# A graph kernel: home borders moved by 20 nodes, two pieces' bf16 parts made on GpSimd, the last sums and the results reordered

**Profiler page.** One profiled execution on the slowest core, in us unless ns is written; L12 is line 12 of the kernel. 1 busy time (PEld: TensorE's weight loads), 2 busy tenths in 40 slices (PEclk: granted clock), 3 DMA queues, 4 the chain that ended last, 5 costly groups with the idle time before them and its releaser, 6 DMA issues.

```text
span 1180.3 us, 44703 instructions
## 1 busy us (share of the span) xinstructions
PE 1001.7 (85%) x18400; PEld 944.4 (80%) x18408; DVE 901.2 (76%) x3301; ACT 708.3 (60%) x1300; POOL 786.9 (67%) x817
## 2 busy tenths in 40 slices
PE   2676545999996995799999999969699999899996
PEld 2575434999996995799999999969699899899554
DVE  7788867887885785488788988859488888677645
ACT  2540003778774774477777777757477777677451
POOL 4777777777777777777777777777777777730000
PEclk9756566999999998799999999989899999999998
DMA  7381102313221321131222332141212111120691
GB/s 225 105 294 23 33 16 59 83 50 85 65 63 36 100 61 37 49 83 51 75 57 51 95 76 51 43 104 45 47 39 39 36 33 30 29 38 2 256 261 30
DMA packets 152434, 87.21 MB, mean 74 GB/s; under 512 B 87257, under 2 KB 149411, under 8 KB 151840
## 3 DMA queue, kind: packets, MB, share of 16 engines
q1 hardware_dynamic: 120228, 70.15, 21.2%
q0 software_dynamic: 25792, 13.26, 4.9%
q10 hardware_dynamic: 6204, 0.86, 0.5%
HBM read 39.88 MB, written 44.31 MB: 71 GB/s over the span
## 4 chain that ended last, share of the span: by engine, by line
POOL 50%; issue 17%; PE 17%; DVE 11%; ACT 2%; DMA 2%; SPq 1%; ACTq 0%; POOLq 0%; DVEq 0%
POOL placed L601 50%; PE bank L1463 3%; PE bank L1233 2%; PE bank L1282 2%; DVE picked L859 2%; PE bank L1337 1%; PE bank L1341 1%; PE bank L1339 1%; PE bank L1318 1%; DMA dst_n<-in_dst_dram 1%; DVE hot L1031 1%; PE bank L1368 1%; PE bank L1374 1%; PE bank L1413 1%; PE bank L1427 1%
## 5 line engine op out<-in xcount | busy, mean ns | idle before, releaser
L601 POOL DMA_INDIRECT placed<-rows,places x759 | 737.0, 971 | 231.2 <-issue 230.6
L1031 DVE TENSOR_SCALAR hot<-number,tile 128x128 bf16<-128x128 uint16 x1800 | 345.3, 273 | 49.3 <-DMA tile<-placed 49.3
L1337 PE MATMUL bank<-V,hotT 128*128 128x128 bf16 x2700 | 301.6, 221 | 0.0
L1339 PE MATMUL bank<-U,hotT 128*128 128x128 bf16 x2700 | 300.8, 221 | 0.0
L1341 PE MATMUL bank<-Cw,rowT 128*128 128x128 bf16 x2700 | 300.3, 220 | 0.0
L1039 DVE SCALAR_TENSOR_TENSOR bank<-bank,hid 128x512 f32<-128x512 f32 (+2 forms) x234 | 161.2, 689 | 128.8 <-ACT hid L705 126.4
L695 ACT ACTIVATE hotT<-bank 128x1024 bf16<-128x1024 bf16 (+2 forms) x234 | 230.7, 986 | 40.5 <-PE bank L1318 39.7
L711 ACT ACTIVATE hid<-bank 128x512 bf16<-128x512 f32 (+2 forms) x234 | 135.9, 581 | 183.6 <-DVE bank L1039 181.5
L1337 PEld LDWEIGHTS bank<-V,hotT 128*128 128x128 bf16 x2700 | 191.4, 99 | 1.7
L1339 PEld LDWEIGHTS bank<-U,hotT 128*128 128x128 bf16 x2700 | 191.3, 99 | 0.0
L1341 PEld LDWEIGHTS bank<-Cw,rowT 128*128 128x128 bf16 x2700 | 190.9, 99 | 0.0
(11 more groups left out here) (225 smaller groups left out, 1040.3 us busy)
## 6 DMA issues: line engine op xcount, KB each, us to landing
placed<-fill SPq DMA_DIRECT2D x9, 1600.0 KB, 10.8
tile<-placed SPq DMA_DIRECT2D x204, 64.0 KB
placed<-rows,places POOLq DMA_INDIRECT x759
blocks_out<-A SPq DMA_DIRECT2D x20, 490.0 KB
A<-blocks_out SPq DMA_DIRECT2D x4, 2450.0 KB, 12.8
blocks_out<-A SPq DMA_DIRECT2D x10, 540.0 KB
A<-blocks_out SPq DMA_DIRECT2D x2, 2700.0 KB, 16.6
ea_in<-in_edge_attr_dram SPq DMA_DIRECT2D x19, 184.0 KB
```

The costliest lines, as they stand in the source:

```text
L601: pool.indirect_dma_start(out=placed, in_=rows[:, m % RR, c, :], in_offset=None, out_offset=bass.IndirectOffsetOnAxis(ap=index, axis=0)).t ...
L1031: ins = v.tensor_scalar(hot[:, k % RH, side, c, :], number[:, at:at + P], who, None, ALU.is_equal)
L1337: nc.tensor.matmul(to, hotT[:, k % 2, c * P:(c + 1) * P], V[:, j, t, :], start=c == 0 and t == 0, stop=False)
L1339: nc.tensor.matmul(to, hotT[:, k % 2, (n + c) * P:(n + c + 1) * P], U[:, i, t, :], start=False, stop=False)
```

**Starting point.**

- median of 3 runs: 1182.98 us
- the profiled execution: its own time: 1182.16 us
- its span: 1180.3 us
- PE (TensorE matmul) busy: 1001.7 us, 85%
- DVE (VectorE) busy: 901.2 us, 76%
- POOL (GpSimd) busy: 786.9 us, 67%
- ACT (ScalarE) busy: 708.3 us, 60%
- mean granted TensorE clock: 0.918
- chain that ended last: POOL 50%, issue 17%, PE 17%, DVE 11%, ACT 2%, DMA 2%

**Reference program.**

```python
# N = 3125 nodes of 32 values, E = 103125 edges sorted by dst, 16 values per edge
edge_index = jnp.stack([src, dst])
# layer 0: for every edge, both ways: relu([x_a, x_b, edge_attr] @ Wf1 + bf1) @ Wf2 + bf2,
# summed at the edge's end; then relu(total @ Wn1 + bn1) @ Wn2 + bn2
x = _layernorm(x + _L0_gnn_ref(x, edge_index, edge_attr_16, ...), axis=-1)
# layer 1: mean of x[src] over the edges of each dst; relu([x, mean] @ W + b)
x = _layernorm(x + _L1_gnn_ref(x, W, b, src, dst), axis=-1)
```

**Change tried.** Three things. (1) The home borders: home 0 covers 68 nodes, the others 88, and the last one the remaining 65 instead of 45. `SHIFT`, the margin before node 0 in windows, grows from 32 to 52, and `chunks_for` asks for 20 nodes' edges less. (2) In the node phase the three bf16 parts of the first two of three pieces are made by GpSimd; the products of the first twelve blocks of the first neighbour group stand before the last chunk's second product on TensorE; ScalarE's norm of the second piece stands after all its relus. (3) The next-to-last result is computed up to its centred values before the last neighbour sums are added, and its scaling after them.

```diff
-HOME, HOMES, SHIFT = 88, 36, 32
+HOME, HOMES, EARLY, SHORT = 88, 36, 32, 20
+SHIFT = EARLY + SHORT
 def chunks_for(s):
-    share = min(1.0, HOME * (SUPERS[s][-1] + 1) / N)
+    share = min(1.0, (HOME * (SUPERS[s][-1] + 1) - SHORT) / N)
     return min(NCH, math.ceil((E * share + P + 6 * (1e5 * share * (1 - share)) ** 0.5) / P))
@@ gpsimd, after the last placement
+        for n, (a, c) in enumerate(LN1[:-1]):
+            pool.wait_ge(s_scaled[n], 1)
+            nc.gpsimd.tensor_copy(x1p[:, a:c, 0:F], x1[:, a:c, :]).then_inc(s_pchain, 1)
+            pool.wait_ge(s_pchain, 3 * n + 1)
+            nc.gpsimd.tensor_tensor(y[:, a:c, :], x1[:, a:c, :], x1p[:, a:c, 0:F], ALU.subtract).then_inc(s_pchain, 1)
+            pool.wait_ge(s_pchain, 3 * n + 2)
+            nc.gpsimd.tensor_copy(x1p[:, a:c, F:2 * F], y[:, a:c, :]).then_inc(s_pchain, 1)
+            pool.wait_ge(s_pchain, 3 * n + 3)
+            nc.gpsimd.tensor_tensor(x1p[:, a:c, 2 * F:3 * F], y[:, a:c, :], x1p[:, a:c, F:2 * F], ALU.subtract).then_inc(s_xp[n], 1)
@@ scalar
             for n, (a, c) in enumerate(LN1):
-                if q and c == j0:
+                if n == 0 and c == j0:
                     norm_by_act(act, n, a, c)
-        norm_by_act(act, len(LN1) - 1, *LN1[-1])
+        for n in range(1, len(LN1)):
+            norm_by_act(act, n, *LN1[n])
@@ vector, homes()
-            link(v.tensor_scalar(home, first, 1.0 / HOME, -(HOME - 1) / (2.0 * HOME), ALU.mult, ALU.add))
+            link(v.tensor_scalar(home, first, 1.0 / HOME, (SHORT - (HOME - 1) / 2.0) / HOME, ALU.mult, ALU.add))
@@ vector, node phase
                 if t == min(whole + 1, NC + 1):
                     spread(n, a, c)
-                    link(scale(n, a, c, x1))
-                if t == min(whole + 2, NC + 1):
-                    parts_of_x1(a, c)
+                    if n < len(LN1) - 1:
+                        scale(n, a, c, x1).then_inc(s_scaled[n], 1)
+                    else:
+                        link(scale(n, a, c, x1))
+                        parts_of_x1(a, c)
@@ vector, neighbour sums
         for n in range(GROUPS):
+            if n == GROUPS - 1:
+                centred_result(n - 1 - FIRST_OUT)
             add_sums(n)
-            if n > FIRST_OUT:
+            if n == GROUPS - 1:
+                scaled_result(n - 1 - FIRST_OUT)
+            elif n > FIRST_OUT:
                 result(n - 1 - FIRST_OUT)
@@ tensor
-        TURN_AT = {(0, 0): [0, 1], (1, 0): [2], ...}
+        TURN_AT = {(0, 12): [0, 1], (1, 0): [2], ...}
-                idle_products(2)
+                if t <= NC:
+                    idle_products(2)
+
+            if t == NC:
+                neighbours(0, 0, LN1[0][1])
         for n in range(GROUPS):
-            neighbours(n)
+            neighbours(n, LN1[0][1] if n == 0 else 0)
```

More of the change, by code:

```diff
@@ L387, in by_places @@
     s_sqd = sem("sqrt_done")
-    s_xp = sem("x1_parts_ready")
+    s_xp = [sem(f"x1_parts{n}") for n in range(len(LN1))]
+    s_scaled = [sem(f"x1_scaled{n}") for n in range(len(LN1) - 1)]
+    s_pchain = sem("gpsimd_chain")
     s_x1T = sem("x1_transposed")
@@ L1121, in parts_of_x1 @@
             link(v.tensor_copy(x1p[:, a:c, F:2 * F], y[:, a:c, :]))
-            v.tensor_tensor(x1p[:, a:c, 2 * F:3 * F], y[:, a:c, :], x1p[:, a:c, F:2 * F], ALU.subtract).then_inc(s_xp, 1)
+            v.tensor_tensor(x1p[:, a:c, 2 * F:3 * F], y[:, a:c, :], x1p[:, a:c, F:2 * F], ALU.subtract).then_inc(s_xp[-1], 1)
         v.tensor_reduce(out=checks[:, 5:6], in_=acc[:, :, HID:HW].rearrange("p j a -> p (j a)"), axis=AX, op=ALU.add)
@@ L1168, in result, with centred_result @@
         def result(n):
+            centred_result(n)
+            scaled_result(n)
+        def centred_result(n):
             a, c = LN2[n]
@@ L1180, in result, with scaled_result @@
             centre(m, a, c, y)
+        def scaled_result(n):
+            a, c = LN2[n]
+            m = len(LN1) + n
             spread(m, a, c)
@@ L1416, in tensor_program, with neighbours @@
         idle_products(8)
+        TURN_AT = {(0, 12): [0, 1], (1, 0): [2], (1, 12): [3], (2, 0): [4], (2, 12): [5], (3, 0): [6]}
+        assert sorted(q for qs in TURN_AT.values() for q in qs) == list(range(NC))
+        def neighbours(n, first=0, end=NB):
+            g = A_ORDER[n]
+            r = A_HOME[g]
+            if n >= KEPT:
+                pe.wait_ge(s_in_A[r], 16 * (1 + sum(A_HOME[o] == r for o in A_ORDER[KEPT:n])))
+            if n >= 2:
+                pe.wait_ge(s_neic, n - 1)
+            else:
+                pe.wait_ge(s_hid3, NT)
+            for j in range(first, end):
+                if n == 0 and j == 0:
+                    pe.wait_ge(s_pads, 2)
+                if n == 0 and j in [a for a, c in LN1]:
+                    pe.wait_ge(s_xp[[a for a, c in LN1].index(j)], 1)
+                for q in TURN_AT.get((n, j), ()):
+                    turn_x1(q)
+                if n > FIRST_OUT + 1 and j == 8:
+                    products(n - 1 - FIRST_OUT)
+                last = nc.tensor.matmul(bank[n % 2][:, 0:A_WIDE[g]], x1p[:, j, :], A_in[r][:, j, 0:A_WIDE[g]], start=j == 0, stop=j == NB - 1)
+            if end == NB:
+                last.then_inc(s_nei, 1)
         for t in range(NC + 2):
```

**Predicted.** GpSimd's row placement was taken to set the time while edges are processed. The sum was 1182.98 - 5.1 (edges) - 0.8 (node phase) - 1.3 (end) = 1175.8 us; predicted 1175.7 us, range 1172 to 1180.

**Outcome.** Run time went down by 0.61%.

The changed kernel takes 1175.21 us (median of 7 runs, 1173.13 to 1175.99) against 1182.98 us before (7 runs, 1179.49 to 1183.86): ratio 0.9939, 95% interval 0.9927 to 0.9951. The ratio is that of the means, 1174.8 and 1182.0 us, which is 7.2 us less; the medians differ by 7.8. The forecast was 1175.7 us.

What follows compares the result with a forecast made beforehand.

Steps and rivals of the forecast that it cites:

- The placement bounds the edge phase, and four scatters are 5.1 us: Edge phase: GpSimd's row placement sets the time; home 34 needs 793 chunks instead of 797, at 1.28 us each, gaining 5.1 us.
- home 35 would not take it back: End of edge phase: home 35 still needs all chunks, but they are placed well before its turn.
- GpSimd makes the parts in 3.7 us, the last chunk's update queues behind twelve products, and the node phase gains 0.8 us: Node phase: VectorE gives up two pieces' bf16 parts, PE loses its 0.99 us wait for the last parts; 0.8 us gained.
- The queueing that the forecast set against the gain: Node phase: the last chunk's update now queues behind twelve neighbour products, counted against the gain without its own size.
- The reordered end gains 1.3 us: End: most of the next-to-last result fills VectorE's 1.47 us idle before the last sums; last result starts about 1.3 us sooner.
- The strongest way for the forecast to fail: Node phase: GpSimd passes of some 2 us delay everything after by 4 us; placement waits another 3 us; about 1183 us.

**Why the prediction was right.**

The main cause of the 7.2 us (ratio 0.9939, interval 0.9927 to 0.9951) is that home 34, the last but one, may start four placed chunks sooner. GpSimd issues the placement without a pause at 1.27 us a scatter, and the last homes wait for it. With the new borders and the smaller needs alone the kernel was 4.5 us faster (2.7 to 6.3 by its interval), and home 34 started 13.0 us before the end of the placement instead of 8.3. With the same borders but the old needs the kernel was not measurably faster (ratio 0.9990, 0.9976 to 1.0004) and the lead was 8.2 us; these two kernels are 2.8 us apart by their means (interval about 1 to 4.6). So it is the number in the wait that pays. That the larger last home or the other lie of the edges adds a part is not excluded by the times, but the stages show none: from home 34's start to the end of the edge tiles both kernels took 54.70 us.

The steps of the forecast (1175.7 us, from a sum of 7.2 us):

- *The placement bounds the edge phase, and four scatters are 5.1 us.* Right: the traces show a step of 4.7 to 5.0 us, and 5.1 once the landing of the last needed scatter (2.1 to 3.7 us) is taken into account; the times show 4.5. That home 35 would not take it back was right too: after home 34's start VectorE waits for no further tile.
- *GpSimd makes the parts in 3.7 us, the last chunk's update queues behind twelve products, and the node phase gains 0.8 us.* Right in kind, too small: the stage took 44.85 us instead of 46.45, a gain of 1.6. The queueing that the forecast set against the gain cost nothing. GpSimd needed 3.1 us for the first piece, the twelve products started 0.2 us later, and VectorE's last update came 24.0 us after the end of the edge tiles, where it came 24.3 us after it before. VectorE no longer makes the second piece's parts behind that update, which took 1.5 us, and so began the last piece's reduction after 24.25 us instead of 25.85. From there to the first own product both kernels took 20.60 us: these 1.6 us are the whole gain. Which of the three edits of this part (GpSimd's parts, TensorE's order, ScalarE's order) it hangs on was not tried. In the four kernels with the old order TensorE also stands idle for 2.13 us before the last second product, and in three of their traces its clock fell in this pause or within 2 us of it; their stage took 46.95, 46.97 and 48.02 us, 0.5 to 1.6 more. In the three with the new order it never fell there. Timed alone, though, the node phase's part was worth 0.6 us with an interval that holds zero.
- *The reordered end gains 1.3 us.* Right in kind and nearly in size: 1.5 to 1.7 us by the traces, comparing kernels whose clock fell for equally long. The wait before the last sums went, and the last result starts 1.95 us after them instead of 3.89. Timed alone it gave 3.7 us (2.4 to 5.0), and both parts together 3.7 us as well, so how the gain of these two divides is not settled by the times; together they are sure, and no stage shows where the end alone would find more than 1.7 us.
- *What the sum left out.* TensorE's clock. In the profiled run of the changed kernel it fell to 1.2 GHz for 3.4 us right after the 2.8 us for which TensorE stood still before home 34, and again after the own products; the edge tiles took 56.32 us instead of 54.69 and the last stage kept 33.57 us against 33.37. The reordered end's gain is just what the second fall cost there. The difference of the two profiled runs, 6.9 us, is then 5.0 for the lead, 2.2 because the placement itself ended sooner, 1.6 for the node stage, less 1.6 for the edge tiles, 0.2 for the last stage and 0.1 for the rest. The 2.2 us look like chance: over seven traces of this and related kernels the placement's end lies between 1042.6 and 1046.8 us, and kernels with the same needs lie at either end. So the total fits better than its terms: a node phase taken too small and a clock left out worked against each other, and that it came within 1 us is in part luck.

The strongest way for the forecast to fail was that GpSimd's passes take 2 us each. They took 0.50 and 0.91 to 0.97 us for 128x384, against VectorE's 0.35 and 0.56. The Trainium skill (GPSIMD Engine Reference, section 3.1, Elementwise) gives a ratio of 1.96 between GpSimd and VectorE for a two-input f32 operation on 2048 elements; here, on 384 elements, it is 1.6 to 1.7, and for this size the measurement decides.

**What to carry to other kernels.**

Where one engine feeds another through a table and never pauses, look for the threshold in the last waits: here no work became less, it was only allowed to start four chunks sooner, and 4.5 of the 5.1 us of four chunks came off the end. When a change moves such a threshold and something else with it, time it with the threshold put back; the profile of one run cannot tell them apart.

Compare stages between marks, not whole runs, and set the granted clock beside every stage: one trace of the kernel before, without a fall of the clock in its last stage, made a reordered end that gains 1.5 to 1.7 us look worth nothing.

**What the runs showed that was not expected.**

- The stretches at the lower clock had two lengths, reckoned from the granted clock of the windows: about 3.4 us in the last stage of five kernels, and 6.8 us, twice that, in a sixth; in the node stage 3.4 us in two kernels and 6.8 us in one. Where TensorE had no slack, 3.4 us of it cost 1.6 to 1.7 us.
- The same two lengths stand behind the wait before home 33, and there they cost nothing in the end. From home 33's start to the wait before home 34 the kernels took 22.1 us with no fall (one), 23.7 with 3.4 us of it (four) and 24.8 to 24.9 with 6.8 us (two), and the wait for the placement was shorter by as much.
- A stand-still does not always bring one. TensorE stood 2.8 us before home 34 in the changed kernel and its clock fell; it stood 3.6 us at the same place in the kernel with the borders taken back, and the clock stayed (windows of PE below). Nor does it need one: in the last stage of the changed kernel the clock fell at about 1137.2 us with TensorE busy throughout, and since the own products began at 1132.5 us its pauses had been of 0.25 us.

```profile
1033.00:1034.00 1.00, 0.47 (x9) 1.00 0.51 82
1034.00:1035.00 1.00, 0.00 (x0) 1.00 0.75 124
1035.00:1036.00 1.00, 0.00 (x0) 1.00 0.82 132
1036.00:1037.00 1.00, 0.00 (x0) 1.00 0.66 108
1037.00:1038.00 1.00, 0.91 (x25) 1.00 0.16 30
```

  What decides it was not tried and stays open.
- The last scatter before home 34 landed in 3.67 us in the trace of the kernel with the node phase's part alone and in 2.1 to 2.6 us in the others, and its home 34 started only 6.7 us before the end of the placement, where the other kernels with the old needs had 8.1 to 8.3. The pace of the scatters differed as well (means of 965 to 971 ns over 755 or 759 of them, 4 us at the end of the placement). Both may be much of why one kernel's runs differ by several us; with one trace of each kernel that is not shown.
